# Constant matmuls in TensorE's waits at both ends of a quantized up projection

### What does this kernel compute?

```python
def _affine_quantize(x):
    amin, amax = (jnp.min(x), jnp.max(x))
    scale = jnp.maximum((amax - amin) / 255.0, 1e-08)
    zp = jnp.clip(jnp.round(-amin / scale) + QMIN, QMIN, QMAX)
    q = jnp.clip(jnp.round(x / scale) + zp, QMIN, QMAX)
    return (q, scale, zp)

def _qlinear(x, W, b):
    xq, sx, zx = _affine_quantize(x)
    wq, sw = _sym_quantize(W)
    acc = jnp.einsum('bsh,oh->bso', xq - zx, wq)
    return acc * (sx * sw) + b

x = x + jnp.tanh(g_xattn[0]) * cross_attention(_layernorm(x), ctx_1024, mask)
h = jax.nn.gelu(_qlinear(_layernorm(x), W1, b1), approximate=False)
out = x + jnp.tanh(g_ffn[0]) * _qlinear(h, W2, b2)
```

### Which lines change?

A helper issues matmuls of 512 columns whose operands are constants that are already in SBUF and whose target is a PSUM bank that nobody reads before it is written anew. It is called in four places: 40 after the last matmul of the output projection, 14 after the small product at the start of the up stage, 72 after the last up matmul, and 16 after the small product at the start of the down stage. Two waits are added ahead of them, for the bank to be free. Nothing else differs.

```diff
+def keep_warm(nc, target, weights, values, count):
+
+    for _ in range(count):
+        nc.tensor.matmul(target, weights, values, start=True, stop=True)
...
                     last.then_inc(self.projected, 1)
+        pe.wait_ge(self.x2_ready, 8 * B + 1)
+        keep_warm(nc, banks[0], k.wh[:, 3, 0, 0:P], k.wh[:, 3, 1], 40)
...
         @block.tensor
         def _(pe):
             par.across(nc, pe, k, turned, spread)
+            keep_warm(nc, ring[RING - 1][:, 1], k.w_int[:, 0, 0:P], k.w_int[:, 0, 0:HALF], 14)
             for n, (kind, i) in enumerate(FLOW):
...
                 last.then_inc(multiplied, 1)
+            pe.wait_ge(gelu_done, done("H", UNITS - RING))
+            keep_warm(nc, ring[(len(FLOW) - RING) % RING][:, 0], k.w_int[:, 0, 0:P], k.w_int[:, 0, 0:HALF], 72)
...
             par.across(nc, pe, k, turned, spread)
+            keep_warm(nc, banks[5][:], k.w_int[:, 1, 0:P], k.w_int[:, 1, 0:HALF], 16)
             for c in range(CH):
```

### Where does the old version spend its time?

The page is one execution under the profiler, slowest core; times in us unless marked ns, Lnnn a source line. Parts: engine busy times, 40 slices in busy tenths (PEclk is TensorE's granted clock), DMA queues, the critical chain, the costliest instruction groups (busy, mean ns, idle before and its releaser), DMA issues. The chain is left out here.

```text
span 1512.8 us, 34312 instructions
## 1 busy us (share of the span) xinstructions
PE 1399.2 (92%) x14598; PEld 578.3 (38%) x14598; DVE 1262.4 (83%) x1313; ACT 898.5 (59%) x1050; POOL 906.9 (60%) x697
## 2 busy tenths in 40 slices
PE   5999999779999999999999999999989869974997
PEld 2444444323333333333333343333334334431443
DVE  5877777588898989898989898989738889998886
ACT  4333233147777777767777767777764878763453
POOL 6421111068888888888888888888865579900100
PEclk9999999999999999999999999999999979996999
DMA  9665565761253123312331233120028526545885
GB/s 306 203 217 185 173 204 170 188 168 41 57 144 86 45 60 89 85 51 54 89 86 49 55 89 85 43 62 19 16 89 292 197 111 269 232 167 195 291 307 208
DMA packets 126925, 207.11 MB, mean 137 GB/s; under 512 B 11956, under 2 KB 65204, under 8 KB 125248
## 3 DMA queue, kind: packets, MB, share of 16 engines
q1 hardware_dynamic: 117504, 186.68, 39.9%
q10 hardware_dynamic: 5856, 9.44, 1.9%
q0 software_dynamic: 3424, 8.95, 1.8%
HBM read 124.29 MB, written 72.35 MB: 130 GB/s over the span
## 5 line engine op out<-in xcount | busy, mean ns | idle before, releaser
L763 POOL TENSOR_TENSOR x<-x 128x512 f32<-128x512 f32 x512 | 662.3, 1308 | 137.3 <-ACT x L817 133.3
L852 DVE TENSOR_REDUCE row_max<-ring 128x1 f32<-128x1024 f32 x512 | 610.2, 1215 | 79.8 <-PE ring L662 76.7
L817 ACT ACTIVATE x<-ring 128x1024 f32<-128x1024 f32 x512 | 513.9, 1024 | 227.6 <-PE ring L724 226.0
L686 PE MATMUL o_acc<-x,v 128*32 128x512 f32 x2048 | 264.6, 592 | 3.2 <-ACT x L817 2.3
L724 PE MATMUL ring<-ffn_w_int 128*32 128x512 f16 x2560 | 194.7, 380 | 2.5 <-DVE row_max L852 0.3
L662 PE MATMUL ring<-ffn_w_int 128*32 128x512 f16 x2560 | 193.8, 379 | 0.5
L695 PE MATMUL sum_acc<-x,ones 128*32 128x512 f32 x1024 | 132.2, 592 | 1.4 <-POOL x L763 1.4
L662 PE MATMUL ring<-x 128*32 128x512 f16 x1536 | 118.9, 390 | 12.6 <-DVE row_max L852 8.4
L1474 PE MATMUL down<-ffn_w_int,hq 128*128 128x512 bf16 x512 | 115.1, 386 | 16.0 <-ACT hq L1460 16.0
L1262 PE MATMUL hid<-xqT,ffn_w_int 128*128 128x512 bf16 x512 | 118.5, 386 | 9.4 <-ACT xqT L1292 8.3
L724 PEld LDWEIGHTS ring<-ffn_w_int 128*32 128x32 f16 x2560 | 63.0, 96 | 152.7 <-DVE row_max L852 78.1
(11 more groups left out here) (208 smaller groups left out, 2058.6 us busy)
## 6 DMA issues: line engine op xcount, KB each, us to landing
scratch_G<-gelu SPq DMA_DIRECT2D x56, 512.0 KB, 2.6
g_in<-scratch_G SPq DMA_DIRECT2D x28, 1024.0 KB, 5.9
x<-in_ctxT SPq DMA_DIRECT2D x8, 1024.0 KB, 7.2
x<-in_x SPq DMA_DIRECT2D x8, 1024.0 KB, 8.9
v<-scratch_V SPq DMA_DIRECT2D x16, 512.0 KB, 7.8
scratch_V<-x SPq DMA_DIRECT2D x28, 256.0 KB, 3.1
out<-x POOLq DMA_DIRECT2D x7, 1024.0 KB, 7.5
ffn_w_int<-scratch_QH SPq DMA_DIRECT2D x20, 256.0 KB, 4.1
```

Of the source, the lines that this page charges most:

```text
L686: last = nc.tensor.matmul(oacc[h * DK:(h + 1) * DK], v[buf][:, kt, h * DK:(h + 1) * DK], prob[:, s % 2, h, part], tile_position=(0, h * DK ...
L763: nc.gpsimd.tensor_tensor(pair[:, s % 2, h], prob[:, s % 2, h, 0], prob[:, s % 2, h, 1], ALU.add).then_inc(pair_done, 1)
L817: nc.scalar.activation(prob[:, s % 2, h], ring[slot][:], ACT.Exp, scale=SM_SCALE).then_inc(exp_done, 1)
L852: nc.vector.tensor_reduce(mraw[:, i:i + 1], ring[slot][:], AX.XY, ALU.max).then_inc(max_done, 1)
```

### What were the times without the change?

| what | us |
|---|---|
| measured, three runs | 1515.02, 1517.72, 1518.13 |
| median | 1517.72 |
| span of the profiled execution (no separate time is listed for it) | 1512.8 |
| busy in that span: PE, DVE, ACT, POOL | 1399.2, 1262.4, 898.5, 906.9 |
| last matmul of the output projection ends | 1204.4 |
| transpose of the up stage's extrema (L1323) starts | 1214.60 |
| small product that spreads them (L1325) ends | 1216.2 |
| first transpose of xq (L1254) starts | 1220.26 |
| first up matmul (L1262) starts | 1225.09 |
| last up matmul ends | 1356.07 |
| transpose of the down stage's extrema (L1323) starts | 1374.84 |
| small product that spreads them (L1325) ends | 1376.4 |
| first down matmul (L1474) starts | 1383.13 |

### Faster or slower?

The edit hardly moved the run time (-0.28%).

The changed kernel takes 1512.22 us (median of 9 runs, 1510.63 to 1515.56) beside 1516.86 us for the kernel before (9 runs, 1515.02 to 1518.13). The ratio is 0.9972 with a 95% interval of 0.9963 to 0.9981, that is 4.3 us less, with 2.9 to 5.6 us inside the interval. The profiled execution took 1512.75 us, its span is 1511.0 us.

What follows compares the result with a forecast made beforehand. TensorE was taken not as the limit but as low in clock, with the first 64 down matmuls on the path to the end. 1517.7 - 2.2 (down side) - 0.8 (up side) = 1514.7 us, range 1512.6 to 1517.6.

Steps and rivals of the forecast that it cites:

- The first 64 down matmuls are on the path, and up to 2.8 us is lost: Down stage start: these matmuls set the end, taking 16.81 us where full clock would take about 14.0.
- The 72 cover the wait: Wait before the down stage: 72 constant matmuls at 0.22 us each cover 15.8 us, ending near 1372.
- 2.2 us on the down side: Down stage start: gain counted out of up to 2.8 us, as gaps of about 3 us may drop the clock.
- The discount for such a gap: Down side: 2.2 us counted instead of up to 2.8, since the clock may fall in gaps of about 3 us.
- 0.8 us on the up side: Up stage start: gain counted out of about 1.2 us, since the clock may fall again before 1225.09.
- the branch that the prediction itself named: Up stage: between the 14 and 1225.09 only short transposes run, about a third busy, so the clock may fall.
- The assumption that 1.2 us of full speed there would reach the end: Up stage: second column half comes about 1.2 us earlier; VectorE's 2.87 us wait for gelu can absorb the whole shift.
- The 72 run at half clock and the transpose comes up to 12 us late: Before the down stage: the 72 take up to 31 us, giving about 1528 us; slower was given 0.05.

Runs made afterwards that it cites:

- the up side alone: Against the kernel before, only the 40 and 14 constant matmuls at the up stage's start added; 1515.48 us beside 1516.28, ratio 0.9993.

### Why the prediction came near in its total and not in its parts

**The measured outcome.** The change took 4.3 us off (1512.22 us beside 1516.86, ratio 0.9972, 0.9963 to 0.9981). The part of it that is shown comes from TensorE's clock at the start of the down stage, and it is carried by the 16 matmuls right before the first down matmul: with them alone the kernel took 1512.39 us beside 1516.28 (ratio 0.9971, 0.9959 to 0.9982), and the stretch from the extrema of the gelu values to the first output addition fell from 25.38 to 22.83 us. The same kernel on another chip took 1513.53 us beside 1515.96 (ratio 0.9981, 0.9972 to 0.9989), with a stretch of 22.82 us, so it is open whether the 16 alone give the whole gain or two thirds of it. The clock is worth about 1.9 us of the 4.3; the rest, about 2 us, is not explained.

**How much the clock gives.** In three executions of unchanged work the granted clock rose 5.8, 3.4 and 2.8 us after the first down matmul, and from that matmul to the first output addition they took 16.83, 15.72 and 15.41 us. A matmul takes 0.43 us at 1.2 GHz and 0.22 at 2.4 GHz, so half of the slow time is lost; without it there remain 13.9 to 14.0 us in each of the three. So the clock alone accounts for how this stretch differs between them. The stretch from the extrema on took 25.38, 24.27 and 23.96 us in three kernels of unchanged work, and 24.08 to 25.42 in four others that had no wide matmuls right before the down stage. It took 22.52, 22.83 and 22.82 us in three of the four executions that had them (the last two are of one kernel), and 25.06 in the fourth, with the 72 and the 16 and nothing at the up stage, where the clock fell in a gap of 3.15 us between the constant matmuls and the real ones. Against the mean of the seven, 24.66, the clock gives about 1.9 us where it holds. Times agree in direction and size, roughly: the 16 with 512 columns beat the 16 with 16 columns by 1.4 us in the medians (0.75 in the means) and by 1.26 us in the stretch; on another chip the wide 16 beat 88 narrow ones by 2.2 us in the medians (1.9 in the means) and by 2.6 us in the stretch. In each pair the intervals of the two ratios overlap.

**"The first 64 down matmuls are on the path, and up to 2.8 us is lost."** The mechanism is right, and the trace of the change has 2.86 us less in the stretch. But 2.8 us was read from one execution, and one near the worst end; other executions of unchanged work lose 1.1 to 1.4 us less. The Trainium skill ("TensorE: Matmul & The Clock Gate", What's actually happening) says that the same kernel shows different numbers of matmuls at half clock from one run to the next. The traces agree: with the same work the clock rose 2.8 to 5.8 us after the first down matmul, and the stretch took 23.96 to 25.38 us.

**"The 72 cover the wait."** They run at full clock and hold it, but that isn't worth anything by itself: with the 72 alone the granted clock was 0.99 from 1358 to 1376 and 0.50 from 1376 to 1384, and the stretch took 25.22 us. In the change itself the clock fell at 1378.7, behind the 72, and only the 16 brought it back, at 1382.1. What decides is how busy TensorE is right before the work that counts. If the clock is already low, the 16 are slow, 5.42 or 6.55 us instead of 3.5, and so reach to 1.36 or 0.22 us before the first down matmul; if it is high, they are over in 3.63 us and leave the gap in which it can fall.

**"2.2 us on the down side."** The discount for such a gap was the right one to make, and 2.2 us is close to the 1.9 that the clock gives where it holds. But as a time it was too small: with the 72 and the 16 alone the kernel took 1512.49 us beside 1516.28 (ratio 0.9973, 0.9962 to 0.9985), 3.8 us less.

**"0.8 us on the up side."** This step failed, and it was the branch that the prediction itself named: only short transposes run between the 14 matmuls and the first up matmul, and the clock fell again. The first four up matmuls took 1.87 us as before. The 14 ran partly at half clock, 4.88 us instead of 3.1, and ended at 1222.3, with the first quantized tile's transposes right behind them; the clock was 1.00 again by then, fell at 1225.1 between the transposes, and the matmuls began at 1226.46. From the extrema of x to VectorE's long wait the change took 39.01 us and the up side alone 39.03, where nine traces without it have a mean of 38.69. The up side alone took 1515.48 us beside 1516.28 (ratio 0.9993, 0.9980 to 1.0006). The assumption that 1.2 us of full speed there would reach the end was not tested, since the clock was low for the first up matmuls in every trace.

**"The 72 run at half clock and the transpose comes up to 12 us late"**, the rival. It didn't happen: the clock was 1.00 from 1356 to 1375, the 72 took 15.70 us and left 1.55 us.

**Why the total came out near all the same.** The sum forecast 3.0 us less than 1517.7, the median of three runs; over nine runs the kernel before has 1516.86. The 1512.22 measured lies 2.5 us below the forecast of 1514.7 and 0.4 us below the lower end of its range, 1512.6; as a difference, 4.3 us lies inside what the range allows, 0.1 to 5.1 us. The clock gave about 1.9, the up side nothing, and something that the prediction had no term for gave the rest, so it is in part luck that the total came out near. The unexplained part shows in kernels whose stretch is not shorter than that of unchanged work: 88 matmuls of 16 columns 0.9987 (0.9977 to 0.9996), 16 of them 0.9990 (0.9981 to 0.9998), the 72 alone 0.9989 (0.9981 to 0.9998). The two waits without matmuls gave 0.9996 (0.9986 to 1.0005), and an unchanged copy 1.0001 (0.9989 to 1.0012). So matmuls of any width that are added around the down stage's start seem to be worth 0.1%, but the intervals overlap with those of the unchanged work, and no trace shows the place. The time before the up stage's extrema varies between 1213.7 and 1216.9 us, and that from the first output addition to the end between 111.2 and 114.5 us, and two executions of one kernel, the one with the 16 alone, differ by 1.9 and 1.4 us in them. Whether it is an effect of the added matmuls, a difference between programs or scatter stays open.

### What carries over to other kernels?

When an engine's clock depends on what it just did, put filler work directly against the work that matters, and check in the trace that it reaches up to it at either clock, since it takes half as long at the high one; filler earlier in the wait did not make the matmuls behind it start at the high clock here, and a gap of 3 us behind it, or a stretch of short instructions, can undo it. Read such a loss from several traces, as the same work lost up to 1.4 us more in one execution than in another. Where a gain is a few us of 1500, measure a control that has the instructions but not their effect, which here took away half of the story, and measure the same kernel twice, which here gave 0.29% and 0.19%.

### What did the runs show of the hardware?

The clock can fall in spite of work that is short and frequent: after the 14 constant matmuls, groups of four transposes of 0.39 to 0.60 us came, the last three 1.15 us apart, and the granted clock went from 1.00 (2.4 GHz) in the window from 1224 to 1225 to 0.50 (1.2 GHz) in that from 1226 to 1227. It can also fall while a short gap is open: TensorE was idle for 3.15 us in one execution, and the clock went from 1.00 to 0.50 at about 1381.5, between two stretches of back-to-back matmuls. In another execution the clock stayed at 1.00 through a gap of 1.47 us at almost the same place. How long the down matmuls ran before the clock rose was 2.8, 3.4 and 5.8 us in three executions of the same work. The Trainium skill ("TensorE: Matmul & The Clock Gate", Wait — 56ns, not 53.3ns?) gives 426.7 ns from start to start at 512 columns for a cold array (1.2 GHz) and 215.7 ns for a warm one (2.4 GHz). The traces agree: the 72 took 15.70 us, 0.22 us each, at a clock of 1.00, and of 16 that took 6.55 us at a clock of 0.50 up to their last two or so, most began 0.43 us apart.
